# A four-stage transformer block: another order for the tail of the projections, biases added by TensorE, and loads in the order of use

### What is the reference?

```python
x = x + _L0_attn_a_ref(_layernorm(x), wq, wk, wv, wo, wg1, wg2, norm_w)   # gated linear attention, 2 heads of 128
x = x + _L0_ffn_ref(_layernorm(x), w_gate, w_up, w_down)                  # fp4 rounding of inputs and weights
x = x + _L0_attn_b_ref(_layernorm(x), Wq, bq, Wk, bk, Wv, bv, Wo, bo)     # rope, causal softmax, 16 heads of 16
x = x + _L0_ffn_ref(_layernorm(x), w_gate, w_up, w_down)

# inside the second attention, the part that the change touches:
q = (qkv @ Wq.T + bq).reshape(B, S, NUM_HEADS, D_HEAD)
k = (qkv @ Wk.T + bk).reshape(B, S, NUM_HEADS, D_HEAD)
v = (qkv @ Wv.T + bv).reshape(B, S, NUM_HEADS, D_HEAD)
q = apply_rope(q, cos, sin)
k = apply_rope(k, cos, sin)
```

### What was edited?

Three things change. (1) In the first FFN, slots from 9 on run a program of their own on every engine (`tail_slot`); three of the four row copies of a tile in these slots are on DVE and one on ACT (before, two and two); DVE takes the rope sum and the last part of the split over from POOL from slot 9 on (before, from slot 8 on). (2) The biases of q, k and v are added by PE, as a third matmul of one contraction row (a row of ones times the bias row) into the same accumulation; DVE's and POOL's additions go, ACT writes v straight to its place, and the bias is loaded as one row and not to all 128 partitions. (3) The two opening blocks go. Their constants are made by POOL at the head of GLA's own block, and the loads are issued there in another order: the identity, the first two tiles of x, the weights of the GLA products, the FFN's gate and up weights, the rest of x, the down weights, masks, and the rest. Waits for loads are split by what is used.

```diff
@@ -286,9 +286,9 @@
         if attention:
             proj = Projection(sb, ps, done, attention)
             proj.free_banks = [ap[:, a, :] for ap in (gate_ps, up_ps) for a in range(2)]
-            last_slot = tiles + ROWS_LAG + 1
+            last_slot, tail_end = TAIL_SLOT, tiles + ROWS_LAG
         else:
-            proj, last_slot = None, tiles + 2
+            proj, last_slot, tail_end = None, tiles + 2, tiles + 2
 
...
-            def project_bias(c):
+            def project_cosines(c):
 
                 dve.wait_ge(done["p_qk_out"], c + 1)
-                V.tensor_tensor(proj.qk[:, c % 2, :], proj.qk[:, c % 2, :], proj.w["bias"][:, 0:2 * D],
-                                ALU.add).then_inc(done["p_qk"], 1)
-
-            def project_cosines(c):
-
-                dve.wait_ge(done["p_qk"], c + 1)
...
-                    if proj and n == 0 and there(t - ROPE_LAG):
-                        project_bias(t - ROPE_LAG)
                     if proj and n == 1 and there(t - ROPE_LAG):
                         project_cosines(t - ROPE_LAG)
                     if proj and n == 5 and there(t - PARTS_LAG):
                         project_rest(t - PARTS_LAG)
-                    if proj and n == 5 and t >= ROPE_TAIL and there(t - ROPE_LAG):
-                        dve.wait_ge(done["p_cosq"], t - ROPE_LAG + 1)
-                        project_rope_sum(t - ROPE_LAG)
-                    if proj and n == 6 and t >= PART_TAIL and there(t - PARTS_LAG):
-                        project_last_part(t - PARTS_LAG)
                     if n == 4:
                         if there(t - 1):
                             H.rescale(dve, t - 1)
                         project_normalise(t - TURN_LAG)
-                if proj and there(t - ROWS_LAG):
-                    for n in range(ROW_GROUPS):
-                        if proj.on_vector(t - ROWS_LAG, n):
-                            project_rows_out(t - ROWS_LAG, n)
+
+            def tail_slot(t, p):
+                if there(t - ROPE_LAG):
+                    project_cosines(t - ROPE_LAG)
+                if there(t - ROWS_LAG):
+                    project_rows_out(t - ROWS_LAG, 0)
+                    project_rows_out(t - ROWS_LAG, 1)
+                if there(t - 2):
+                    add_down(t - 2)
+                    project_stats(t - 2)
+                if there(t - PARTS_LAG):
+                    project_rest(t - PARTS_LAG)
+                if there(t - ROWS_LAG):
+                    project_rows_out(t - ROWS_LAG, 2)
+                if there(t - TURN_LAG):
+                    project_normalise(t - TURN_LAG)
+                if there(t - ROPE_LAG):
+                    dve.wait_ge(done["p_cosq"], t - ROPE_LAG + 1)
+                    project_rope_sum(t - ROPE_LAG)
+                if there(t - PARTS_LAG):
+                    project_last_part(t - PARTS_LAG)
+
             in_slots(slot, front.READY - 4, last_slot)
+            in_slots(tail_slot, last_slot, tail_end)
...
-                pool.wait_ge(done["p_qk"], c + 1)
+                pool.wait_ge(done["p_qk_out"], c + 1)
...
-            def project_values(c):
-
-                pool.wait_ge(done["p_v_out"], c + 1)
-                G.tensor_tensor(
-                    attention["V"][:, c, 0:HEADS_B * VW].rearrange("p (h n) -> p h n", n=VW)[:, :, 0:DH],
-                    proj.v[:, :].rearrange("p (h d) -> p h d", d=DH),
-                    proj.w["bias"][:, 2 * D:3 * D].rearrange("p (h d) -> p h d", d=DH),
-                    ALU.add).then_inc(done["p_v"], 1)
-
...
                 if proj and there(t - ROPE_LAG):
                     project_rope(t - ROPE_LAG)
-                    if t < ROPE_TAIL:
-                        project_rope_sum(t - ROPE_LAG)
-                    project_values(t - ROPE_LAG)
+                    project_rope_sum(t - ROPE_LAG)
                 if ahead(t + 4):
                     front.deviation(pool, t + 4)
                 if there(t):
                     H.round_all(pool, t)
                 if ahead(t + 3):
                     X.round_all(pool, t + 3)
-                if proj and t < PART_TAIL and there(t - PARTS_LAG):
+                if proj and there(t - PARTS_LAG):
                     project_last_part(t - PARTS_LAG)
 
+            def tail_slot(t, p):
+                if there(t - TURN_LAG):
+                    project_deviation(t - TURN_LAG)
+                if there(t - ROPE_LAG):
+                    project_rope(t - ROPE_LAG)
+
             in_slots(slot, front.READY - 4, last_slot)
+            in_slots(tail_slot, last_slot, tail_end)
...
             def project_v_out(c):
 
                 act.wait_ge(done["p_v_mm"], c + 1)
-                if c >= 1:
-                    act.wait_ge(done["p_v"], c)
-                A(proj.v[:, :], proj.bank(c, "v")[:, 0:D], ACT.Copy).then_inc(done["p_v_out"], 1)
+                A(attention["V"][:, c, 0:HEADS_B * VW].rearrange("p (h n) -> p h n", n=VW)[:, :, 0:DH],
+                  proj.by_head(proj.bank(c, "v")[:, 0:D]), ACT.Copy).then_inc(done["p_v_out"], 1)
...
-                if proj and t >= TAIL_SLOT and there(t - MATMUL_LAG):
-                    project_turned(t - MATMUL_LAG)
...
-                if proj and t < TAIL_SLOT and there(t - MATMUL_LAG):
+                if proj and there(t - MATMUL_LAG):
                     project_turned(t - MATMUL_LAG)
...
+            def tail_slot(t, p):
+                if there(t - MATMUL_LAG):
+                    project_turned(t - MATMUL_LAG)
+                if there(t - PARTS_LAG):
+                    project_first_part(t - PARTS_LAG)
+                    project_second_part(t - PARTS_LAG)
+                if there(t - MATMUL_LAG):
+                    project_qk_out(t - MATMUL_LAG)
+                project_rows_out(t, 3)
+                if there(t - MATMUL_LAG):
+                    project_v_out(t - MATMUL_LAG)
+
             in_slots(slot, front.READY - 4, last_slot)
+            in_slots(tail_slot, last_slot, tail_end)
 
         @block.tensor
...
                 for k in range(KD):
-                    last = nc.tensor.matmul(proj.bank(c, "qk"), proj.xnT[:, k, :], proj.w["qkv"][:, k, 0:2 * D],
-                                            start=k == 0, stop=k == KD - 1)
-                last.then_inc(done["p_qk_mm"], 1)
+                    nc.tensor.matmul(proj.bank(c, "qk"), proj.xnT[:, k, :], proj.w["qkv"][:, k, 0:2 * D],
+                                     start=k == 0, stop=False)
+                nc.tensor.matmul(proj.bank(c, "qk"), mem["ones_row"][:, :], proj.w["bias"][:, 0:2 * D],
+                                 start=False, stop=True).then_inc(done["p_qk_mm"], 1)
 
             def project_v(c):
 
                 pe.wait_ge(done["p_v_out"] if proj.alone(c) else done["p_qk_out"], c + (not proj.alone(c)))
                 for k in range(KD):
-                    last = nc.tensor.matmul(proj.bank(c, "v")[:, 0:D], proj.xnT[:, k, :],
-                                            proj.w["qkv"][:, k, 2 * D:3 * D], start=k == 0, stop=k == KD - 1)
-                last.then_inc(done["p_v_mm"], 1)
+                    nc.tensor.matmul(proj.bank(c, "v")[:, 0:D], proj.xnT[:, k, :],
+                                     proj.w["qkv"][:, k, 2 * D:3 * D], start=k == 0, stop=False)
+                nc.tensor.matmul(proj.bank(c, "v")[:, 0:D], mem["ones_row"][:, :], proj.w["bias"][:, 2 * D:3 * D],
+                                 start=False, stop=True).then_inc(done["p_v_mm"], 1)
 
             def project_turn_x(c):
 
+            def tail_slot(t, p):
+                if there(t - MATMUL_LAG):
+                    project_turn_x(t - MATMUL_LAG)
+                for n in range(ROW_GROUPS - 1):
+                    project_turn_rows(t, n)
+                if there(t - MATMUL_LAG):
+                    project_qk(t - MATMUL_LAG)
+                project_turn_rows(t, ROW_GROUPS - 1)
+                if there(t - MATMUL_LAG):
+                    project_v(t - MATMUL_LAG)
+
             in_slots(slot, front.READY - 4, last_slot)
+            in_slots(tail_slot, last_slot, tail_end)
 
...
 
-        with nc.Block() as setup:
-            @setup.gpsimd
-            def _(pool):
-                nc.gpsimd.memset(state[:], 0.0)
-                nc.gpsimd.memset(state_s[:], 0.0)
-                nc.gpsimd.memset(turns[:], 0.0)
-                nc.gpsimd.memset(ones[:], 1.0)
-                nc.gpsimd.memset(minus_one[:], -1.0)
-
-            @setup.vector
-            def _(dve):
-                for hd in range(HEADS_A):
-                    nc.vector.tensor_copy(eye2[:, hd, :], ident[:, :])
 
         @block.sync
         def _(sp):
+            for dst, src, loaded in loads["first"]:
+                sp.dma_start(dst, src).then_inc(loaded, 16)
+            sp.wait_ge(done["zeroed"], 2)
+            for dst, src, loaded in loads["rows_first"]:
+                sp.dma_start(dst, src).then_inc(loaded, 16)
```

(129 more changed lines are left out.)

### Where does the old version spend its time?

The page is one execution under the profiler, slowest core; times in us unless marked ns, Lnnn a source line. Parts: engine busy times, 40 slices in busy tenths (PEclk is TensorE's granted clock), DMA queues, the critical chain, the costliest instruction groups (busy, mean ns, idle before and its releaser), DMA issues. The chain is left out here.

```text
span 626.2 us, 8902 instructions; the slowest of 8 cores (619.3 to 626.2 us)
## 1 busy us (share of the span) xinstructions
PE 497.6 (79%) x2866; PEld 334.1 (53%) x2866; DVE 435.5 (70%) x1046; ACT 244.5 (39%) x527; POOL 270.5 (43%) x401
## 2 busy tenths in 40 slices
PE   1467678887887779897876558999999987889986
PEld 1457677777785446564644343444444324556654
DVE  0468998988766389999534548898677731788861
ACT  2443344234113211225665634566656783211210
POOL 3268778788554166688723100000010021466540
PEclk9756687678769699999888869999999998989987
DMA  7910000000000200000000000000000000000000
GB/s 244 211 54 1 1 1 1 1 1 1 1 2 1 68 1 1 1 1 1 1 0 1 2 1 2 2 2 2 2 1 3 1 1 2 1 10 8 18 17 17
DMA packets 8525, 10.65 MB, mean 17 GB/s; under 512 B 992, under 2 KB 8032, under 8 KB 8416
## 3 DMA queue, kind: packets, MB, share of 16 engines
q1 hardware_dynamic: 8480, 10.10, 6.1%
HBM read 8.98 MB, written 1.05 MB: 16 GB/s over the span
## 5 line engine op out<-in xcount | busy, mean ns | idle before, releaser
L1932 DVE TENSOR_REDUCE att_maxes<-att_MX 128x1 f32<-128x512 f32 (+3 forms) x192 | 93.7, 550 | 20.5 <-PE att_MX L2069 14.1
L2044 ACT ACTIVATE att_PT<-att_ST 128x512 f32<-128x512 f32 (+3 forms) x192 | 83.2, 493 | 37.9 <-PE att_ST L2102 26.7
L2066 PE MATMUL att_MX<-att_KT,att_QT 128*128 128x512 bf16 (+3 forms) x192 | 60.9, 337 | 6.9 <-DVE att_maxes L1932 3.4
L2099 PE MATMUL att_ST<-att_QT,att_KT 128*128 128x512 bf16 (+3 forms) x192 | 60.6, 328 | 2.8 <-ACT att_PT L2044 2.3
L2007 POOL TENSOR_TENSOR x_all<-x_all,att_w_bo 128x256 f32<-128x256 f32 x8 | 5.8, 724 | 127.8 <-DVE x_all L1967 127.6
L1482 PE MATMUL gla_score_ps<-gla_qq,gla_kk 128*128 128x64 f32 x224 | 51.4, 360 | 10.4 <-POOL gla_ks L1208 7.2
L1482 PEld LDWEIGHTS gla_score_ps<-gla_qq,gla_kk 128*128 128x128 f32 x224 | 48.9, 270 | 14.8 <-issue 8.7
L688 PE MATMUL ffn_shared_ps<-wdT,ffn_hqT 128*128 128x256 f32 x192 | 52.2, 417 | 1.9 <-ACT ffn_hqT L560 1.9
L688 PEld LDWEIGHTS ffn_shared_ps<-wdT,ffn_hqT 128*128 128x128 f32 x192 | 37.8, 207 | 19.1 <-issue 9.4
L586 PE MATMUL ffn_up_ps<-wuT,ffn_xqT 128*128 128x352 f32 x128 | 45.3, 479 | 0.0
L586 PE MATMUL ffn_gate_ps<-wgT,ffn_xqT 128*128 128x352 f32 x128 | 43.6, 486 | 0.9 <-ACT ffn_xqT L566 0.9
(11 more groups left out here) (217 smaller groups left out, 1239.7 us busy)
## 6 DMA issues: line engine op xcount, KB each, us to landing
x_all<-x SPq DMA_DIRECT2D x1, 1024.0 KB, 7.1
att_KT<-const_fills SPq DMA_DIRECT2D x1, 1024.0 KB, 14.3
att_QT<-const_fills SPq DMA_DIRECT2D x1, 1024.0 KB, 6.7
out<-x_all SPq DMA_DIRECT2D x8, 128.0 KB, 1.7
att_QT<-L_ffn_w_down SPq DMA_DIRECT2D x1, 704.0 KB, 8.8
att_QT<-L_ffn_w_gate SPq DMA_DIRECT2D x1, 640.0 KB, 7.0
att_QT<-L_ffn_w_up SPq DMA_DIRECT2D x1, 640.0 KB, 8.7
gla_mask<-const_level_masks SPq DMA_DIRECT2D x1, 448.0 KB, 5.6
```

Source lines behind the costliest of these rows:

```text
L1932: VE.tensor_reduce(maxes[:, ph, hh, i % HALF_TILES, half:half + 1], MX[:, u % UNIT_RING, 0:unit_keys(i, half)[0]], AX.X, ALU.max).then_inc ...
L2044: A(PT[:, m % 2, hh, cs:QHALF], ST[:, (GROUP * m + hh) % SCORE_RING, cs:QHALF], ACT.Exp, scale=SCALE_B).then_inc(done["exp"], 1)
L2066: last = mm(MX[:, u % UNIT_RING, 0:keys], QT[:, PHASES[ph][0], h, at:at + P], KT[:, h, k_first:k_first + keys], start=True, stop=not masked)
L2099: last = mm(ST[:, n % SCORE_RING, cs:QHALF], KT[:, h, kt * P:(kt + 1) * P], QT[:, qh, h, cs:QHALF], start=True, stop=not diag)
```

### How fast was the old version?

| | us |
|---|---|
| median of 3 runs | 629.7 (626.62 to 629.87) |
| the profiled execution, its own time | 628.02 |
| its span (slowest core; others from 619.3) | 626.2 |
| busy in the span: PE, DVE | 497.6 (79%), 435.5 (70%) |
| busy in the span: POOL, ACT | 270.5 (43%), 244.5 (39%) |

### What happened to the run time?

The edit saved 2.6% of the run time.

The changed kernel takes 611.9 us (611.7 to 612.1) against 628.65 us before: ratio 0.9737, 95% interval 0.9699 to 0.9774. One more execution took 642.0 us with four cores at a granted TensorE clock of 0.80 to 0.82 (the others 0.88 to 0.89); such slow executions are left out of all medians and ratios here. The profiled execution took 611.68 us, its span on the slowest core is 609.9 us (before 626.2).

The account below looks back on a forecast made before the run. The prediction took loads and block ends to bound the start, engines waiting for each other the tail, and PE the full slots. Its terms, -8 - 8 + 3 = -13, gave 616 us, range 607 to 623 us.

Parts of the forecast that it names:

- two gains: Savings forecast at the start of the kernel and in the projection tail, 8 us each.
- the price set against them: Bias matmuls of five tiles in full slots, where PE is busy, counted as 3 us added.
- The opening, forecast 8 us: Kernel start: DVE's first weight piece moves from 22.51 to about 13 us; most of 9 us reaches the end, 8 counted.
- The 1 us taken off for the level masks: Kernel start: 8 counted of the 9 us, since the level masks now queue behind all FFN weights.
- The tail, forecast 8 us net of its biases: Slots 9 to 11 save 1.5 us each, the next two 2 each; PE limits slots with products at 7 to 7.5 us.
- The loop that it named: Tail: engines wait for one another through ACT's copies and DVE's last steps in 8.93 us slots; the new order breaks this.
- The biases in full slots, forecast 3 us: Full slots: five tiles' biases go to busy PE, at most 7.5 us; 3 counted because DVE loses its addition.
- the bound (7.5 us: Full slots: most that the bias matmuls on PE could add, five tiles at 1.5 us each.
- strongest case for a slower kernel, 640 us: Late masks and x cancel the opening's gain, tail stays wait-bound plus 4.5 us of biases, full slots add 7.5; slower 0.03.

### Why was the prediction right, and where its terms were off?

The direction and the range (607 to 623 us) held; the likeliest time, 616 us, was 4 us too high. That it came so near is in part luck: two gains were larger than forecast, and the price set against them was larger too. The main cause of the measured outcome, 16.8 us (628.65 to 611.9), is two removed waits, less what the new bias matmuls cost:

- DVE no longer waits at the start for weights that it doesn't need yet: on the slowest core the FFN phase starts at 199.15 us and not at 209.37. With the old opening put back alone the kernel took 622.8 us, 10.9 us more.
- The engines no longer wait in a ring in the projection tail: from slot 9 to the attention it takes 37.3 us and not 49.0. With the old slot program put back alone, the stretch took 51.1 us and the kernel 626.0 us, 14.1 us more (17.0 by the ratios).
- The biases on PE take back 10 of these us: with the biases alone put back on DVE and POOL the kernel took 601.3 us, ratio 0.9579. So this part of the change is a loss.

**The opening, forecast 8 us, traced 10.2.** The prediction said that DVE's first weight piece moves from 22.51 to about 13 us, when the gate rows have landed, and that most of that reaches the end. It moved to 13.17: the last of the gate rows were issued at 4.7 us and took 8.3 us to land, and DVE's step on the first products, which started at 12.83, stands just ahead of it with no idle time between. All of the 9.3 us reached the FFN phase, with 0.9 us more from the rest of GLA. The 1 us taken off for the level masks queuing behind the weights was not needed: they were issued at 11.27 us and landed 10.2 us later, at 21.5; DVE's first step on the diagonal, which comes before their use, starts at 23.67. The step was right, and its discount was not. That the wait and not the missing blocks holds most of the gain is shown by the changed kernel with that single wait for all rows: 619.7 us. That the wait alone isn't enough is shown by the kernel before with the wait alone split: 623.7 us, 4.7 us faster than before by the ratio.

**The tail, forecast 8 us net of its biases, traced 11.7.** The prediction said that PE becomes the limit of the slots with products, at 7 to 7.5 us; it did, at 7.25 us, 94% busy. Its own parts (1.5 us in each of three slots, 2 in each of two) add up to 8.5 and not to 8. They were too low in what they compared with: the 8.93 us of slot 9 stood for all of slots 9 to 11, but slot 10 took 10.5 us before (331.64 to 342.14), at a granted clock of 0.84 and not 1.00, and from slot 11 to the attention 29.57 us fell to 22.85, 6.7 us where 5.5 were counted. The loop that it named was the right one: DVE's row copies stood behind its last part, and that behind ACT's copies. With the old slot program put back, DVE stood idle 5.15 us for ACT and copied at 336.46 us rows that had been ready since 330.8. A row copy moved from ACT to DVE is a part of the same gain: with two copies on ACT in the new order the stretch took 41.8 us and the kernel 617.8. The granted clock rose along with the new order, from 0.83 to 0.91 over the stretch; how much of the 11.7 us is the clock's was not separated, but at 1.00 in both a slot of the old program with the biases on PE took 9.68 us, and one of the new 7.25.

**The biases in full slots, forecast 3 us, traced 5.3 on the slowest core and 8.2 by the median of the eight cores.** This is the term with the wrong reasoning. The prediction had the bound (7.5 us, from half of the 1.94 and 1.08 us of the products, 1.5 us a tile) and PE busy 15.77 of 16 us beside it, and then took more than half of it off because DVE loses its addition. DVE was not the limit: PE was busy 23.35 of 23.89 us in two full slots before and 27.39 of 27.47 after, at a granted clock of 1.00 in both, and DVE went from 21.52 to 19.52. That is 1.8 us a slot, all of the bias matmuls' time on PE (1.05 and 0.62 us) and more than the 1.5 of the bound. With the biases back on DVE and POOL the two slots took 23.90 us, as before the change.

Over all five slots the slowest core makes the price look small, because its granted clock was 0.85 and 0.89 in slots 6 and 7 before and 1.00 after: it went from 59.2 to 64.4 us, while the median of the eight cores went from 58.6 to 66.8, and to 56.4 with the biases back on DVE and POOL. In slot 8 the granted clock fell the other way, from 0.82 on every core to 0.72 on five of eight, and the slot went from 9.5 us to 12.3; the one core with 1.00 took 9.0. In the tail, where the prediction counted 4.5 us into its slots, the biases cost 4.3 (37.3 to 33.0). The time of the kernel is that of its slowest core, which is why all this shows as 10 us there; the span of the median core was 608.2 us, and 595.2 with the biases back.

The prediction's strongest case for a slower kernel, 640 us, needed all three at once (opening lost to late masks, tail bound as before, biases in full). Only the last came, and on the median core it came in full.

The parts add up within their noise: undone one at a time they are 10.9 + 17.0 - 9.9 = 18.0 us by the ratios and 10.9 + 14.1 - 10.6 = 14.4 by the medians, against 16.8 measured; by the two traces 10.2 + 11.7 - 5.3 - 0.3 = 16.3, where 0.3 us is what the slots ahead of slot 4 and the phases behind the tail lost.

On the price of such a matmul: the bias matmul of one contraction row and 512 columns took 1.05 us from its start to the next (269.65 to 270.70), a product with 128 rows 0.96 (half of the 1.92 from 267.73 to 269.65). The Trainium skill, page "TensorE: Matmul & The Clock Gate", section "Why this matters for your kernels", says of a small contraction (K is the number of contraction rows) that "K=32 single mm = same time as K=128". This trace agrees within a tenth, and for a single row.

### What carries over to other kernels?

When work moves between engines, price it on the engine that gets it, in the stretch where it lands, and take nothing off for the engine that loses it unless that one was the limit: an addition of 0.7 to 1.5 us on DVE, which had slack, became 1.4 to 1.8 us per tile on PE, which had none. Order an engine's program so that steps whose inputs are ready, such as copies that free a buffer, stand ahead of steps that wait for another engine; in a tail, where little else fills the gaps, a ring of such waits sets the slot. Split a wait for loads by what is used first, and look for what stands behind it: splitting it was worth 4.7 us alone, and 10.9 together with an earlier start of the work ahead of it. And look at more than one core before a difference of a few us is put down to an edit: in the changed kernel the same five slots took 62.8 to 67.5 us on the eight cores of one execution.

### What did the runs show of the hardware?

The timeline of PE in a full slot of the changed kernel, the q, k product and its bias (L629, L631) and the v product and its bias (L638, L640), each with what starts behind it:

```profile
267.73 1.98 PE L629 MATMUL ffn_p_misc<-att_w_qkv,ffn_p_xnT 128*128 128x512 f32 x4
...
269.64 0.29 PEld L631 LDWEIGHTS ffn_p_misc<-att_w_bias,ones_row 1*128 1x128 f32 x2 [0.76 <-issue]
269.65 1.12 PE L631 MATMUL ffn_p_misc<-att_w_bias,ones_row 1*128 1x512 f32 x2
...
270.70 3.05 PE L705 MATMUL ffn_shared_ps<-wdT,ffn_hqT 128*128 128x256 f32 x12
...
273.68 1.13 PE L638 MATMUL ffn_p_misc<-att_w_qkv,ffn_p_xnT 128*128 128x256 f32 x4
...
274.74 0.69 PE L640 MATMUL ffn_p_misc<-att_w_bias,ones_row 1*128 1x256 f32 x2
...
275.36 2.63 PE L601 MATMUL ffn_gate_ps<-wgT,ffn_xqT 128*128 128x352 f32 x8
```

A matmul with one contraction row and 512 float32 columns holds PE about as long as one with 128 rows: 1.05 us against 0.96, from start to start; the one of 256 columns took 0.62 us to the next start, against 0.53 for half of the v product. And DVE's bias addition on 128 x 512 (before, and with the biases put back) took 1.47 to 1.52 us in two of the five full slots, 0.69 to 0.97 in the other three, and 0.68 us in the tail, with the same shape: a duration from one stretch is not the price in another.
